# A Swin block on one core: the MLP's second product by 64-column weights, biases added by VectorE, first keys spread from PSUM

### What is the reference?

```python
h = _ln(x, ln1_g, ln1_b)                       # x: 32 x 32 x 32 x 64, float32
h = jnp.roll(h, (-4, -4), axis=(1, 2))
win = _window_partition(h, 8)                  # 512 windows of 64 tokens, 64 channels
q, k, v = jnp.split(win @ qkv_w + qkv_b, 3, axis=-1)      # 4 heads of 16
attn = jnp.einsum('bnhd,bmhd->bhnm', q, k) * hd ** (-0.5) + bias + mask
attn = jax.nn.softmax(attn)
out = jnp.einsum('bhnm,bmhd->bnhd', attn, v).reshape(nB, N, C) @ proj_w + proj_b
x = x + jnp.roll(_window_reverse(out, w, B, H, W), (4, 4), axis=(1, 2))
h2 = _ln(x, ln2_g, ln2_b)
return x + jax.nn.gelu(h2 @ fc1_w + fc1_b) @ fc2_w + fc2_b     # 64 -> 256 -> 64
```

### What was edited?

The second product of the MLP takes 64 tokens of the hidden layer as weights and the 64 columns of `w2` as moving data, and its result has tokens on partitions, so that VectorE adds it to x directly from the two banks of `work`, one for each piece in turn; the copy to `y2T` and the transposes back are gone. VectorE adds the MLP's bias to x once the piece is centred, and the projection's bias (`add_y_bias`) at two steps of each group; the bias matmuls are gone. The keys of image 0 are spread by two VectorE operations from PSUM with a mask of even and odd partitions, the first scores are put right behind them, and QK of image 1 goes into the start. The buffers of squares are four in place of two, and the sums of squares of group 1 come at step 0, behind the first scores. The diff, its core (declarations of the tiles left out):

```diff
@@ -74,13 +73,14 @@
     tasks = [(1, "QK", 2), (1.5, "V", 1), (3, "QK", 3), (3.5, "V", 2), (5.5, "V", 3)]
     if not last:
         tasks += [(2, "XT", 0), (4, "XT", 1), (5, "QK", GI), (7, "QK", GI + 1), (7.5, "V", GI)]
-    tasks += [(0, "QK", 1)] if first else [(4.5, "Y", 0), (6.5, "Y", 1)]
+    if not first:
+        tasks += [(4.5, "Y", 0), (6.5, "Y", 1)]
     return sorted(tasks)
 
 
 def all_tasks():
 
-    found = [(-1, "XT", 0, 0), (-1, "XT", 0, 1), (-1, "QK", 0, 0), (-1, "V", 0, 0)]
+    found = [(-1, "XT", 0, 0), (-1, "XT", 0, 1), (-1, "QK", 0, 0), (-1, "V", 0, 0), (-1, "QK", 0, 1)]
     for g in range(GROUPS):
         for s, kind, i in group_tasks(g == 0, g == GROUPS - 1):
             of = g + 1 if kind == "XT" or i >= GI else g - 1 if kind == "Y" else g
@@ -104,7 +104,7 @@
             "scale": (0, 1, 2, 3)}
 
 LN_STEPS_FIRST = {"sum": (-1,) * 4, "mean": (-1, None, -1, -1), "centre": (-1,) * 4,
-                  "square": (-1,) * 4, "square_sum": (-1,) * 4, "rstd": (0, 0, 1, 1),
+                  "square": (-1,) * 4, "square_sum": (0,) * 4, "rstd": (0, 0, 1, 1),
                   "scale": (1, 1, 2, 2)}
 
 
@@ -119,8 +119,8 @@
     return found
 
 
-PARAM_COLUMNS = [("wqkv", 3 * P), ("gain", 2), ("shift", 2), ("bqkv", 3), ("bf1", 2), ("bproj", C),
-                 ("bf2", 1), ("rpb", HEADS * N), ("mask", 2 * P), ("proj", C), ("w1", 2 * P),
+PARAM_COLUMNS = [("wqkv", 3 * P), ("gain", 2), ("shift", 2), ("bqkv", 3), ("turn", 2), ("bf1", 2), ("bproj", C),
+                 ("bf2", C), ("rpb", HEADS * N), ("mask", 2 * P), ("proj", C), ("w1", 2 * P),
                  ("w2", 2 * C)]
 
 
@@ -277,7 +271,7 @@
             def spread_keys(of, i):
 
                 par = i % 2
-                sp.wait_ge(k_copied, COUNT["QK", of, i])
+                sp.wait_ge(k_copied, COUNT["QK", of, i] - 1)
                 for w in range(2):
                     for odd in range(2):
                         sp.dma_start(kX[par][C * w + odd:C * (w + 1):2, odd, :],
@@ -474,24 +466,6 @@
                         bias[:, at, :].rearrange("q (h p m) -> q h p m", h=HEADS, p=2), r, m,
                         ALU.add).then_inc(bias_made, 1)
 
-            def make_rows():
-
-                dve.wait_ge(y_bias_made, 1)
-                nc.vector.tensor_scalar(y_upper[:, :].bitcast(I32), y_bias[:, :].bitcast(I32), UPPER,
-                                        None, ALU.bitwise_and).then_inc(upper_made, 1)
-                dve.wait_ge(zeroed, 2)
-                nc.vector.tensor_copy(pick_r[:, :], pick[:, :])
-                dve.wait_ge(upper_made, 1)
-                nc.vector.tensor_copy(y_rows[:, :].rearrange("q (a f) -> q a f", f=C),
-                                      y_upper[:, :].unsqueeze(1).to_broadcast([P, WIN, C]))\
-                  .then_inc(rows_made, 1)
-                dve.wait_ge(rows_made, 1)
-                a, b = (t[32:64, :].unsqueeze(1).to_broadcast([32, WIN, C]) for t in (y_bias, y_upper))
-                nc.vector.tensor_tensor(y_rows[32:64, :].rearrange("q (a f) -> q a f", f=C), a, b,
-                                        ALU.subtract).then_inc(rows_made, 1)
-                nc.vector.tensor_scalar(w1[:, :], w1raw[:, :], gain[:, 1:2], None, ALU.mult)\
-                  .then_inc(w1_ready, 1)
-
             dve.wait_ge(bias_made, 3)
 
             def bias_and_max(n):
@@ -530,20 +504,22 @@
                         dve.wait_ge(x_loaded[group % 2], 16 * COPIES * (group // 2 + 1))
                         dve.wait_ge(ln_mean, means_before(group - 1, 3))
                     row_sum(x[:, group * ROW + i * PIECE:][:, 0:PIECE], i)
-                if n < 0:
-                    square_sums(n)
-
-            def square_sums(n):
-                for group, i in ln_at("square_sum", n):
-                    square_sum(PIECES * group + i, i)
 
             def sum2(s):
 
                 dve.wait_ge(ln_mean, MEANS + max(s - 3, 0))
                 row_sum(x[:, s * PIECE:(s + 1) * PIECE], s % PIECES)
 
+            def add_y_bias(g, half):
+
+                dve.wait_ge(ln_centred, PIECES * (g + 1))
+                dst = x[:, g * ROW + half * 2 * PIECE:][:, 0:2 * PIECE].rearrange("q (a f) -> q a f", f=C)
+                nc.vector.tensor_tensor(dst, dst, y_bias[:, :].unsqueeze(1).to_broadcast([P, 2 * WIN, C]),
+                                        ALU.add).then_inc(y_biased, 1)
+
             def add_y(of, w):
                 dve.wait_ge(work_ready["Y"], COUNT["Y", of, w])
+                dve.wait_ge(y_biased, 2 * (of + 1))
                 rows = x[:, of * ROW:(of + 1) * ROW]
                 if w == 0:
                     dst = rows.rearrange("q (p c) -> q p c", p=2)[:, :, SHIFT * C:SHIFT * C + PIECE]
@@ -558,8 +534,17 @@
                                                    ALU.add)
                 done.then_inc(y_added, 1)
 
-            make_rows()
+            nc.vector.tensor_scalar(w1[:, :], w1raw[:, :], gain[:, 1:2], None, ALU.mult)\
+              .then_inc(w1_ready, 1)
+
+            dve.wait_ge(y_bias_made, 1)
             norm(-1)
+
+            dve.wait_ge(params_ready, 5)
+            dve.wait_ge(work_ready["QK"], 1)
+            for odd in range(2):
+                nc.vector.tensor_scalar(kX[0][:, odd, :], work[1], bqkv[:, 1:2], turn[:, odd:odd + 1],
+                                        ALU.add, ALU.mult).then_inc(first_keys, 1)
             for n in range(PAIRS + TAIL):
                 if n < PAIRS:
                     bias_and_max(n)
@@ -570,30 +555,39 @@
                     if kind == "Y":
                         add_y(of, i)
                 norm(n)
+                if n < PAIRS and n % STEPS in (3, 5):
+                    add_y_bias(n // STEPS, (n % STEPS - 3) // 2)
             for kind, of, i in tasks_at(PAIRS + TAIL - 0.5):
                 add_y(of, i)
 
             dve.wait_ge(y_added, COUNT["Y", GROUPS - 1, 1])
 
-            for s in range(S + 3):
-                if s >= 3:
-                    dve.wait_ge(y2_ready, s - 2)
-                    dst = x[:, (s - 3) * PIECE:(s - 2) * PIECE]
-                    nc.vector.tensor_tensor(dst, y2_bank[:, :], dst, ALU.add).then_inc(out_ready, 1)
+            for s in range(S + 2):
+                if s >= 2:
+                    dve.wait_ge(y2_ready, s - 1)
+                    dve.wait_ge(bf2_added, s - 1)
+                    dst = x[:, (s - 2) * PIECE:(s - 1) * PIECE]
+                    nc.vector.tensor_tensor(dst, work[s % 2], dst, ALU.add).then_inc(out_ready, 1)
                 if s + 4 < S:
                     sum2(s + 4)
                 if PIECES <= s + 2 < S:
                     scale_rows(S + s + 2, (s + 2) % PIECES)
                 if PIECES <= s + 3 < S:
                     square_sum(S + s + 3, (s + 3) % PIECES)
+                if s < S:
+
+                    dve.wait_ge(ln_centred, S + s + 1)
+                    dst = x[:, s * PIECE:(s + 1) * PIECE].rearrange("q (a f) -> q a f", f=C)
+                    nc.vector.tensor_tensor(dst, dst, bf2[:, :].unsqueeze(1).to_broadcast([P, WIN, C]),
+                                            ALU.add).then_inc(bf2_added, 1)
 
         @block.scalar
         def _(act):
             def square(u, j, centred):
                 act.wait_ge(ln_centred, centred)
-                if u >= 2:
-                    act.wait_ge(ln_sq, u - 1)
-                nc.scalar.activation(squares[j % 2][:, :], xn[:, j * PIECE:(j + 1) * PIECE], ACT.Square,
+                if u >= PIECES:
+                    act.wait_ge(ln_sq, u - PIECES + 1)
+                nc.scalar.activation(squares[j % PIECES][:, :], xn[:, j * PIECE:(j + 1) * PIECE], ACT.Square,
                                      scale=float(C) ** -0.5).then_inc(ln_squares, 1)
 
             def take(kind, of, i):
@@ -605,8 +599,9 @@
                                          work2[:, :].rearrange("q (c i r) -> q c i r", c=WIN, r=WIN),
                                          ACT.Copy).then_inc(xT_copied, 1)
                 elif kind == "QK":
-                    nc.scalar.activation(kT[par][:, :], work[1], ACT.Identity, bias=bqkv[:, 1:2])\
-                      .then_inc(k_copied, 1)
+                    if (of, i) != (0, 0):
+                        nc.scalar.activation(kT[par][:, :], work[1], ACT.Identity, bias=bqkv[:, 1:2])\
+                          .then_inc(k_copied, 1)
                     nc.scalar.activation(qT[par][:, :], work[0], ACT.Identity, bias=bqkv[:, 0:1],
                                          scale=float(HD) ** -0.5).then_inc(q_copied, 1)
                 elif kind == "V":
@@ -684,21 +679,13 @@
                                          ACT.Gelu_apprx_tanh, bias=bf1[:, half:half + 1])\
                       .then_inc(gelu_done, 1)
 
-            def copy_y2T(s):
-                act.wait_ge(fc2_ready, s + 1)
-                nc.scalar.activation(y2T[s % 2][:, :], fc2_bank[:, :], ACT.Identity, bias=bf2[:, 0:1])\
-                  .then_inc(y2T_copied, 1)
-
             copy_xT2(0)
```

(99 more changed lines are left out.)

### What does the profiler show before the change?

The page is one execution under the profiler, slowest core; times in us unless marked ns, Lnnn a source line. Parts: engine busy times, 40 slices in busy tenths (PEclk is TensorE's granted clock), DMA queues, the critical chain, the costliest instruction groups (busy, mean ns, idle before and its releaser), DMA issues.

```text
span 542.4 us, 18222 instructions
## 1 busy us (share of the span) xinstructions
PE 481.4 (89%) x7998; PEld 323.2 (60%) x7998; DVE 346.1 (64%) x506; ACT 385.1 (71%) x534; POOL 358.8 (66%) x376
## 2 busy tenths in 40 slices
PE   0845998999999999899899999997899999999994
PEld 0623777777776777777687777785334444434441
DVE  3754587778778669678678678682455555555521
ACT  0242879778868867877877877864788888888872
POOL 1638689759768868858858867940477666677610
PEclk9975999999999999999999999999999999999998
DMA  8200432401400500500100110100003302311333
GB/s 158 50 21 19 118 74 56 111 24 27 114 23 23 118 23 22 119 23 22 41 23 23 37 27 22 32 13 2 1 1 79 79 10 70 77 38 40 79 74 81
DMA packets 10165, 27.05 MB, mean 50 GB/s; under 512 B 3432, under 2 KB 3432, under 8 KB 8168
## 3 DMA queue, kind: packets, MB, share of 16 engines
q1 hardware_dynamic: 10088, 25.91, 20.3%
HBM read 9.11 MB, written 8.39 MB: 32 GB/s over the span
## 4 chain that ended last, share of the span: by engine, by line
PE 64%; ACT 10%; POOL 10%; DVE 8%; DMA 3%; issue 2%; SPq 1%
PE work L706 20%; PE outs L706 13%; PE trans L804 7%; PE trans L706 7%; POOL probs L373 6%; PE scores L706 5%; PE work L897 3%; PE work L719 3%; ACT probsT L648 3%; ACT vX L617 3%; PE scores L844 3%; POOL stat_rstd L339 2%; DMA params<-in_params 2%; DVE negmax L508 2%; DVE probs L502 2%
## 5 line engine op out<-in xcount | busy, mean ns | idle before, releaser
L373 POOL TENSOR_TENSOR probs<-probs,negmax 128x1024 f32<-128x1024 f32 x64 | 121.7, 1901 | 48.5 <-DVE negmax L508 48.5
L502 DVE TENSOR_TENSOR probs<-scores,bias 128x1024 f32<-128x1024 f32 x64 | 78.2, 1222 | 57.2 <-PE scores L706 57.1
L339 POOL TENSOR_TENSOR stat_rstd<-stat_var,minus_half 128x8 f32<-128x8 f32 (+1 forms) x62 | 104.9, 1691 | 5.0
L648 ACT ACTIVATE probsT<-trans 128x1024 f32<-128x1024 f32 x64 | 65.5, 1024 | 35.2 <-PE trans L804 34.8
L643 ACT ACTIVATE probs<-probs 128x1024 f32<-128x1024 f32 x64 | 67.7, 1058 | 32.0 <-POOL probs L373 31.2
L706 PEld LDWEIGHTS outs<-vX,probsT 128*64 128x64 f32 x2048 | 64.9, 138 | 30.9 <-issue 30.1
L706 PE MATMUL scores<-kX,qT 32*64 32x128 f32 x2048 | 73.2, 281 | 11.1 <-DMA kX<-kT 9.7
L344 POOL TENSOR_TENSOR xn<-x,stat_mean 128x256 f32<-128x256 f32 (+1 forms) x91 | 77.1, 865 | 4.1
L508 DVE TENSOR_REDUCE negmax<-probs 128x16 f32<-128x1024 f32 x64 | 78.1, 1220 | 2.2
L706 PE MATMUL outs<-vX,probsT 128*64 128x34 f32 x2048 | 72.1, 226 | 1.4 <-ACT probsT L648 1.4
L418 DVE TENSOR_REDUCE stat_sq<-squares 128x8 f32<-128x512 f32 x64 | 43.2, 681 | 47.1 <-ACT squares L596 47.0
(11 more groups left out here) (73 smaller groups left out, 709.1 us busy)
## 6 DMA issues: line engine op xcount, KB each, us to landing
kX<-kT SPq DMA_DIRECT2D x128, 64.0 KB, 2.0
x<-in_x SPq DMA_DIRECT2D x32, 224.0 KB
out<-x SPq DMA_DIRECT2D x28, 224.0 KB
x<-in_x SPq DMA_DIRECT2D x32, 32.0 KB
out<-x SPq DMA_DIRECT2D x28, 32.0 KB
out<-x SPq DMA_DIRECT2D x16, 56.0 KB
params<-in_params SPq DMA_DIRECT2D x1, 709.0 KB, 11.9
out<-x SPq DMA_DIRECT2D x16, 8.0 KB
```

Of the source, the lines that this page charges most:

```text
L339: nc.gpsimd.tensor_tensor(stat_rstd[:, cols], stat_var[:, cols], minus_half[:, cols], ALU.pow).then_inc(ln_rstd, pieces)
L373: nc.gpsimd.tensor_tensor(e, e, top, ALU.add).then_inc(shifted, 1)
L502: nc.vector.tensor_tensor(e[:, :].rearrange("q (u a m) -> q a u m", u=2, a=2), scores[:, :].rearrange("q (a u m) -> q a u m", a=2, u=2), b ...
L648: nc.scalar.activation(probsT[n % 2][:, :], trans[:, :], ACT.Copy)\
```

### How fast was the old version?

| what | value |
|---|---|
| time, median of 3 runs (lowest, highest) | 544.55 us (544.47, 544.81) |
| time and span of the profiled execution | 544.55 us, 542.4 us |
| TensorE busy over the span | 481.4 us, 89% |
| ScalarE, GpSimd, VectorE busy | 385.1 (71%), 358.8 (66%), 346.1 us (64%) |
| granted TensorE clock, 0 to 27, 27 to 54, 54 to 520 us | 1.00, 0.62, 1.00 |
| L706 outs, product of probabilities and values, 128x34 moving, 2048 instructions | 72.1 us busy, mean 226 ns |
| L706 work<-y_rows, bias of the projection, 128x512, two for each Y (6 in 200 to 255 us) | median 436 ns |
| L373, shift by GpSimd, 64 | 121.7 us busy, mean 1901 ns |

### What happened to the run time?

The edit saved 3.7% of the run time.

The kernel after took 524.85 us (median of 4, 524.49 to 525.39), beside 544.68 us of the kernel before on the same chip: a ratio of 0.9632, 95% interval 0.9615 to 0.965, some 20 us less. The profiled execution has a span of 523.4 us, 19.0 less than before.

A forecast was written before the change was run, and what follows sets the result against it. The prediction took TensorE to bound the MLP outright and to be busy 331 of 356 us in attention. Gains of 9 (MLP), 4 (attention), 4.5 (start) and 1.5 (end) summed to 19 us: 525.5 us, between 510 and 540.

The forecast's parts named there:

- The term for the MLP's rhythm: MLP: four transposes dropped, second product as 64 matmuls of 64 columns; net about 0.3 us a piece, 9 us over 32.
- The 2.0 us: MLP's second product: 64 instructions of 64 columns, estimated at one every 31 ns from the weighing of values' 29 ns.
- The relief of ScalarE: MLP: ScalarE loses 0.69 us a piece and VectorE gains as much, but neither becomes the longest.
- The strongest way to a slower kernel: MLP's second product: weight loads and 64-column matmuls don't overlap, 45 ns pitch, 2.9 us a product, 19 us lost in all.
- The 552 us: Whole kernel, if loads and matmuls don't overlap and VectorE's adds delay the scores; slower by over 0.2% given 0.09.
- The term for attention: Attention: 32 bias matmuls go, 7 us; VectorE's 16 adds may lose half of it again, so 4 us gained.
- Its first half: Attention: the 32 bias matmuls, 436 ns each and about half overlapped, cost 7 us.
- Its second half: Attention: VectorE's 16 adds of about 1.2 us, at steps with another add, may lose half of the gain again.
- The term for the start: Start: two VectorE operations from PSUM, about 1.3 us, replace key copy, DMA issue and landing (31.83 to 37.88 us); 4.5 us gained.
- little more: Start: perhaps a little gain beyond the 4.5 us, as TensorE idles less at the low clock; no size given.
- The term for the end: End of the MLP's last piece: it loses a copy and a transpose, 1.5 us gained.

### Why was the prediction right in the time, and where its terms were not?

The forecast was 525.5 us, between 510 and 540, and 524.85 was measured. The main cause is the one forecast: TensorE, busy all the time in the MLP and 331 of 356 us in attention, got less work. Half of the gain is the MLP's second product, which takes a piece from 4.81 to 4.52 us. With that product alone put into the kernel before, it took 533.83 us (ratio 0.9811), with the projection's bias by VectorE alone 539.5 us (0.9904), with the first keys from PSUM alone 540.04 us (0.9921). The three savings add to 3.64% (1.89 + 0.96 + 0.79), the whole change saved 3.68%; with intervals of 0.2 to 0.35% to either side of a part, they add up to within 3 us or so.

The term for the MLP's rhythm, 0.3 us a piece, 9 us over 32, was right: the chain shows 0.29 us, and with that product alone in the kernel before the stretch from the first to the last piece is 8.4 us shorter. Its parts as forecast (0.5 for the transposes and 1.75 for the old product, less 2.0 for the new) make 0.25 us, and were rounded up; the chain shows 0.44 (0.59 less the 0.15 that the transposes left over now pay), 1.87 and 2.02, so that two of the parts were off by about 0.1 us, one each way. The 2.0 us came from a product with 34 moving columns that had an instruction with its own weights every 29 ns. That 64 columns go at nearly the same pace as 34 is what carried the estimate, and the kernel after with only 32 of the 64 columns moved shows it: 1.99 us, and 524.41 us in all. The Trainium skill, in "TensorE: Matmul & The Clock Gate", section "Back-to-back issue gap", has the gap of one matmul to the next at a floor of about 25 ns for any number of columns up to 64; the 31.6 and 31.1 ns for the two widths here, with a load before each matmul, agree with a floor, a little above that figure. The Trainium skill, on the same page, section "LDWEIGHTS (loading the stationary operand)", has a load take the number of weight columns divided by 1.2 in ns, 53 for 64 columns, which one behind another would be an estimate of 3.4 us a product; the measured 2.02 us shows that here they did not follow one another like that. The relief of ScalarE was rightly given no worth: the kernel after, with a 0.63 us copy for each piece put back on ScalarE, took 523.22 us.

The strongest way to a slower kernel was that weight loads and matmuls would not overlap, 45 ns an instruction. In the trace the loads of a product are busy 1.78 us inside the 1.98 us in which its matmuls are, so they do overlap. The 552 us given for that way do not come out of its terms: 544.55 and 19, less 4.5 and 1.5, are 557.6 us with no gain from attention, and 553.6 with one of 4.

The term for attention, 4 us, was too small. Its first half, that the bias matmuls cost 7 us, was about right: a pair of them cost 0.46 us 14 times, and 0.64 us the last two times, where nothing overlapped them: 7.7 us. Its second half, that VectorE's adds give half of it back, was mis-sized: in the kernel after without the adds a steady group takes the same 40.54 us, and they cost about 2 us in all, in the first and the last group. They did not take the forecast 1.2 us each but up to 2.97, and GpSimd's operations beside them took longer as well, 3.02 us in place of 2.04 for the pair beside the first add; in the steady groups neither delays the steps. So the net is between 5 and 6 us, as the bias alone shows with about 5.

The term for the start, 4.5 us, was right for the part by itself (4.6 us at step 8 with the keys alone) and 1 too high for the whole, where the first group pays for VectorE's adds (3.5 us). The two VectorE operations took 1.54 us, where 1.3 was forecast, and the first scores began 4.15 us earlier; the scores themselves took 1.10 us in place of 2.03, at a granted clock of 1.00 in place of 0.50, which is the "little more" that was forecast.

The term for the end, 1.5 us, was too small: from the last piece's first product to the end 15.01 us became 11.87, 3.1 less. It counted a copy and a transpose of the last piece. The chain before has more that is gone (start, duration, what):

```profile
529.31 1.89 PE work L706 x8
...
531.22 0.70 ACT y2T L689
...
531.96 1.94 PE work L706 x8
533.90 0.60 PE work L897 x4
...
534.52 0.70 DVE x L582
...
535.36 0.64 PE work L897 x4
...
536.02 0.69 DVE x L582
```

The last second product began 2.65 us after the last but one, since the copy of the piece before had first to empty `fc2_bank`, and behind it came that piece's transposes back and its add, 0.60 and 0.70 us, before the last piece's own. After, the two products follow without a gap, and one add ends the chain:

```profile
512.59 0.86 PE outs L693 x4
513.44 3.91 PE work L693 x128
517.35 0.02 issue
517.37 0.69 DVE x L570
```

What was not in the forecast at all is a loss at the border of attention and MLP. The first product of the first piece took 2.08 us in place of 1.13, at a mean granted clock of 0.55 from 370 to 373 us and 0.50 from 373 to 376, which is 1.2 of TensorE's 2.4 GHz. The kernel after (first product of the MLP, then length, PE, PEld, DVE, ACT, POOL, clock, DMA of three stretches):

```profile
371.07 2.08 PE L693 MATMUL trans<-xT,w 64*128 64x512 f32 x4 [1.68 <-DVE x L533]
...
367.00:370.00 3.00, 1.16 (x64) 1.02 (x64) 1.72 (x2) 0.87 (x1) 0.00 (x0) 1.00 0.02 5
370.00:373.00 3.00, 1.93 (x6) 1.00 (x8) 2.70 (x6) 0.00 (x0) 1.30 (x2) 0.55 0.00 0
373.00:376.00 3.00, 3.00 (x12) 1.17 (x9) 0.00 (x0) 2.22 (x3) 1.52 (x3) 0.50 0.00 0
```

and the kernel before:

```profile
381.40 1.13 PE L706 MATMUL trans<-xT,w 64*128 64x512 f32 x4 [1.68 <-DVE x L557]
...
378.00:381.00 3.00, 1.72 (x66) 1.22 (x66) 1.21 (x3) 0.00 (x0) 0.00 (x0) 1.00 0.00 0
381.00:384.00 3.00, 2.60 (x14) 1.30 (x14) 1.42 (x3) 1.44 (x2) 1.90 (x4) 1.00 0.00 0
```

TensorE had been busy 1.16 of the 3 us from 367 to 370, while it waited for the last projections and VectorE; the kernel before had bias matmuls in that stretch too (1.65 and 1.72 us of 3, from 375 to 381) and kept its clock. From the first to the last piece the kernel after needs 140.46 us, the kernel before with the MLP's new product alone, and so with the bias matmuls in, 137.59. In all five traces without the bias matmuls (the kernel after, the same with the added ScalarE copy, with half the columns or without VectorE's adds, and the kernel before with the bias moved to VectorE alone) that first product took 2.02 to 2.08 us; in the three with them (the kernel before, with the MLP's part alone, with the keys alone) 1.13. That the missing matmuls let the clock fall is drawn from this agreement of the traces and not shown by a run of its own, as no run put other work into that wait. The loss was 1.4 to 2.9 us from one trace to another, by the starts of the first three pieces; why it differs is open.

So the closeness of 525.5 to 524.85 us is in part luck. By place the kernel after gained 3.52 us up to step 8 of attention, 6.81 in the rest of it, 8.40 in the MLP (by the run with the MLP's part alone) and 3.14 at the end, and lost 2.87 at the border: 19.0 us. The loss, which the forecast left out, hid that attention and the end gave more than their terms.

### What carries over to other kernels?

Swapping the operands of a product, so that its result lies as the next step wants it, pays as long as the many small matmuls cost little more than the few wide ones (here 2.02 us in place of 1.87, with transposes of 0.59 us saved); read the pace of small matmuls with their own weights from a product that the kernel already has, by taking the first one's duration off a batch and dividing by the rest. Operations given to an engine with idle time were free here in the steady rhythm, but not in the first and last groups, so cost those apart, and read how long they and the operations beside them take from the trace. And work taken from TensorE can give some of the gain back where that work filled a wait: look at the granted clock right behind each long wait.

### What did the runs show of the hardware that was not expected?

A product of 64 matmuls with 128x64 weights took 2.02 us with 64 moving columns and 1.99 with 32, in float32 at full clock. Two 512-column bias matmuls that are 0.71 us busy cost the rhythm 0.46 us. The granted clock fell to 0.50 between attention and MLP once these matmuls were gone, for some 7 us (its mean was 0.55, 0.50 and 0.82 in the three windows of 3 us from 370 us on), and the first two pieces of the MLP then began 4.76 us apart in place of 2.50. A VectorE add of 128x1024 took 1.22 us at its shortest and 2.97 us at its longest, and two GpSimd operations of 128x512 took 3.02 us beside such an add and 2.04 without.
